# Packing one attention stream's queries and keys by DMA instead of TensorE, in a fused two-layer transformer kernel

### What is the reference?

```python
x = x + attention0(layernorm(x))   # 16 heads of width 8, softmax over 256 keys
x = x + moe_ffn(layernorm(x))      # 8 experts of hidden width 512, gates by 1.5-entmax
x = x + attention1(layernorm(x))   # 16 heads of width 8, rotary embedding, biases
x = x + gated_ffn(layernorm(x))    # silu(x wg) * (x wu), then wd; weights are integers / 127
```

```python
scores = einsum('bhtd,bhsd->bhts', q, k) / sqrt(8)
out = softmax(scores, -1) @ v
```

### Which lines change?

The stream (1, 1), attention 1 of sample 1, leaves `PACKED_BY_PE`, so its eight placing steps (`q10` to `q13`, `k10` to `k13`, two matmuls each) and their eight copies by ScalarE are gone, and the three DMAs of `pack_parts(1, 1)` come in their place. Before, its packed tile shared the buffer of stream (0, 1). Now it lies in the first 2048 columns of `w1_hi`, the high parts of the expert weights, which 16 chunks of sample 1's expert stage must have read before GpSimd clears them. Four of the 42 keep-busy matmuls, all among the first 18, are left out. All slot and bank tables were made anew.

```diff
-PACKED_BY_PE = [(0, 0), (1, 1)]
+PACKED_BY_PE = [(0, 0)]
...
-        pack = [pack0, [pack0[b] if (1, b) in PACKED_BY_PE else sb(f"pack1_{b}", [P, HG * 2 * T], F32R) for b in range(B)]]
+        pack1 = [sb("pack1_0", [P, HG * 2 * T], F32R), w1_hi[:, 0:HG * 2 * T]]
+        pack = [pack0, pack1]
...
             def clear_pack(l, b):
 
+                if (l, b) == (1, 1):
+                    pool.wait_ge(S["hidden_ready"], NCH * b + HG * 2 * T // P)
                 for w in range(2):
                     g.memset(by_side(l, b, w).bitcast(F32), -float(w)).then_inc(S["pack_cleared"][l][b], 1)
...
-WARM_AT = [35, 39, 56, 74, 91, 108, 126, 143, 160, 177, 195, 203, 212, 220, 238, 251, 255, 304, 593, 601, 659, 818, 822, 831, 969,
-    1409, 1452, 4013, 4053, 4136, 4165, 4270, 4358, 4471, 4943, 5291, 5374, 5460, 5527, 5531, 5540, 5548]
+WARM_AT = [35, 39, 56, 74, 91, 108, 126, 143, 160, 177, 195, 237, 245, 333, 610, 614, 676, 835, 839, 848, 985, 1452, 1456, 4033,
+    4267, 4287, 4321, 4378, 4382, 4501, 5027, 5309, 5366, 5633, 5637, 5645, 5654, 5663]
...
-SYNC_AT = {('pack1', 0): 3372, ('store', 0): 5394, ('store', 1): 5559}
+SYNC_AT = {('pack1', 0): 3397, ('pack1', 1): 4358, ('store', 0): 5470, ('store', 1): 5634}
...
-    (1, 0): [3533, 3538, 3755, 3760, 3925, 4035, 4074, 4291],
-    (1, 1): [4435, 4488, 4511, 4577, 4612, 4679, 4787, 4861],
+    (1, 0): [3591, 3596, 3775, 3780, 3963, 4060, 4072, 4355],
+    (1, 1): [4518, 4549, 4606, 4653, 4682, 4739, 4862, 4936],
```

More of the change, by code:

```diff
@@ L91 @@
     (0, 0): [4, 2, 0, 4, 4, 2, 4, 0],
[3 rows of a table removed]
[3 rows of a table added]
 }
 VALUES_AT = {
[L98 to L101, removed]
+    (0, 0): [744, 910, 1041, 1138],
+    (0, 1): [1296, 1386, 1530, 1664],
+    (1, 0): [4121, 4403, 4567, 4700],
+    (1, 1): [4880, 5075, 5093, 5152],
 }
@@ L105 @@
     (0, 0): [6, 1, 6, 6],
-    (0, 1): [5, 4, 1, 2],
-    (1, 0): [4, 6, 6, 6],
-    (1, 1): [6, 5, 3, 6],
+    (0, 1): [5, 4, 2, 1],
+    (1, 0): [5, 0, 7, 6],
+    (1, 1): [7, 4, 1, 6],
 }
 HIDDEN_AT = {
[4 rows of a table removed]
[4 rows of a table added]
 }
 HIDDEN_BANKS = {
-    (0,): [5, 4, 3, 6, 5, 3, 1, 7, 5, 3, 6, 5, 0, 1, 5, 0, 5, 6, 0, 5, 6, 3, 7, 3, 2, 5, 2, 3, 0, 1, 3, 7],
-    (1,): [5, 1, 3, 5, 1, 7, 6, 2, 0, 7, 4, 0, 7, 4, 4, 0, 7, 2, 6, 4, 5, 7, 6, 3, 5, 4, 5, 1, 6, 6, 7, 6],
+    (0,): [3, 4, 7, 0, 3, 5, 6, 5, 0, 2, 5, 0, 6, 4, 4, 5, 0, 7, 6, 7, 0, 4, 1, 0, 3, 7, 0, 6, 2, 1, 4, 5],
@@ L121 @@
+    (1,): [4, 5, 2, 7, 0, 0, 4, 7, 2, 3, 7, 2, 1, 6, 2, 3, 6, 3, 1, 7, 0, 5, 3, 4, 5, 0, 1, 4, 7, 7, 3, 2],
 }
 RESULTS_AT = {
[4 rows of a table removed]
[4 rows of a table added]
 }
 RESULT_BANKS = {
-    (0,): [2, 7, 4, 1, 1, 6, 4, 0],
-    (1,): [4, 3, 5, 0, 2, 3, 1, 0],
-}
-SINGLE_AT = {('P0xa', 0): 232, ('P0xb', 0): 242, ('P0k', 0): 264, ('P0q', 0): 286, ('P0v', 0): 308, ('k00', 0): 343,
[14 rows of a table removed]
-SINGLE_BANKS = {('P0xa', 0): 7, ('P0xb', 0): 1, ('P0k', 0): 6, ('P0q', 0): 7, ('P0v', 0): 3, ('k00', 0): 1, ('q00', 0): 0,
[12 rows of a table removed]
+    (0,): [3, 7, 2, 1, 2, 4, 3, 6],
@@ L165 @@
+    (1,): [5, 6, 5, 6, 2, 3, 1, 0],
+}
+SINGLE_AT = {('P0xa', 0): 232, ('P0xb', 0): 254, ('P0k', 0): 268, ('P0q', 0): 298, ('P0v', 0): 316, ('k00', 0): 347,
[13 rows of a table added]
+SINGLE_BANKS = {('P0xa', 0): 6, ('P0xb', 0): 3, ('P0k', 0): 0, ('P0q', 0): 5, ('P0v', 0): 1, ('k00', 0): 6, ('k03', 0): 3,
[11 rows of a table added]
 MAXIMA_AT = {
[4 rows of a table removed]
[4 rows of a table added]
 }
 PROBS_AT = {
[4 rows of a table removed]
[4 rows of a table added]
 }
 HEADS_AT = {
[L180 to L183, removed]
+    (0, 0): [789, 956, 1098, 1183],
+    (0, 1): [1402, 1431, 1593, 1709],
+    (1, 0): [4166, 4448, 4612, 4744],
+    (1, 1): [4936, 5146, 5157, 5197],
@@ L184 @@
 }
 RELUS_AT = {
[4 rows of a table removed]
[4 rows of a table added]
 }
 GATINGS_AT = {
-    (0,): [2121, 2146, 2171, 2269, 2535, 2620, 2718, 2802],
-    (1,): [2956, 3090, 3348, 3446, 3618, 3714, 3920, 4026],
-}
-SCALAR_AT = {('P0xa', 0): 251, ('P0xb', 0): 264, ('P0k', 0): 299, ('P0q', 0): 317, ('P0v', 0): 343, ('q00', 0): 379,
[10 rows of a table removed]
-VECTOR_AT = {('places', 0, 0): 237, ('places', 0, 1): 245, ('places', 0, 2): 253, ('places', 0, 3): 260, ('places', 0, 4): 276,
[3 rows of a table removed]
-    ('J0b', 0, 0): 1396, ('m03', 1, 0): 1438, ('Mxa', 0, 0): 1543, ('Mxb', 0, 0): 1551, ('Mxb', 0, 1): 1559, ('Mxa', 0, 1): 1567,
-    ('R', 0, 0): 1607, ('O0a', 1, 0): 1732, ('shift', 0, 0): 1739, ('O0a', 1, 1): 1756, ('O0b', 1, 0): 1776, ('O0b', 1, 1): 1803,
-    ('J0b', 1, 0): 1951, ('J0a', 1, 0): 2024, ('Mxa', 1, 0): 2357, ('Mxb', 1, 0): 2366, ('Mxb', 1, 1): 2374, ('Mxa', 1, 1): 2382,
-    ('R', 1, 0): 2446, ('shift', 1, 0): 2468, ('B2', 0, 0): 2486, ('P1q', 0, 0): 3192, ('P1q', 0, 1): 3208,
-    ('rope_low', 0, 0): 3284, ('P1k', 0, 0): 3298, ('P1k', 0, 1): 3314, ('rope_k', 0, 0): 3334, ('rope_low', 0, 1): 3370,
[8 rows of a table removed]
@@ L228 @@
-STATS_AT = {('0', 0, 0): 147, ('0', 0, 1): 155, ('0', 1, 0): 268, ('0', 1, 1): 284, ('M', 0, 0): 1405, ('M', 0, 1): 1413,
-    ('M', 1, 0): 2043, ('M', 1, 1): 2079, ('1', 0, 0): 2843, ('1', 0, 1): 2854, ('1', 1, 0): 4047, ('1', 1, 1): 4055,
-    ('F', 0, 0): 4985, ('F', 0, 1): 4993, ('F', 1, 0): 5262, ('F', 1, 1): 5282}
+    (0,): [2095, 2141, 2188, 2225, 2538, 2570, 2777, 2822],
+    (1,): [2972, 3078, 3286, 3452, 3676, 3743, 3917, 4045],
+}
+SCALAR_AT = {('P0xa', 0): 254, ('P0xb', 0): 276, ('P0k', 0): 311, ('P0q', 0): 329, ('P0v', 0): 346, ('q00', 0): 393,
[8 rows of a table added]
@@ new lines @@
+VECTOR_AT = {('places', 0, 0): 245, ('places', 0, 1): 253, ('places', 0, 2): 261, ('places', 0, 3): 294, ('places', 0, 4): 302,
[3 rows of a table added]
+    ('J0b', 0, 0): 1413, ('m03', 1, 0): 1464, ('Mxa', 0, 0): 1555, ('Mxb', 0, 0): 1563, ('Mxb', 0, 1): 1571, ('Mxa', 0, 1): 1579,
+    ('R', 0, 0): 1668, ('O0a', 1, 0): 1761, ('O0b', 1, 0): 1796, ('shift', 0, 0): 1803, ('O0b', 1, 1): 1829, ('O0a', 1, 1): 1849,
+    ('J0b', 1, 0): 1925, ('J0a', 1, 0): 2019, ('Mxa', 1, 0): 2406, ('Mxa', 1, 1): 2414, ('Mxb', 1, 0): 2422, ('Mxb', 1, 1): 2430,
+    ('B2', 0, 0): 2499, ('R', 1, 0): 2512, ('shift', 1, 0): 2534, ('P1q', 0, 0): 3270, ('P1q', 0, 1): 3307, ('P1k', 0, 0): 3323,
+    ('P1k', 0, 1): 3339, ('rope_k', 0, 0): 3359, ('rope_low', 0, 0): 3377, ('rope_low', 0, 1): 3395, ('B2', 1, 0): 3659,
[8 rows of a table added]
@@ L232 @@
+STATS_AT = {('0', 0, 0): 147, ('0', 0, 1): 155, ('0', 1, 0): 237, ('0', 1, 1): 269, ('M', 0, 0): 1421, ('M', 0, 1): 1429,
+    ('M', 1, 0): 2071, ('M', 1, 1): 2116, ('1', 0, 0): 2846, ('1', 0, 1): 2854, ('1', 1, 0): 4066, ('1', 1, 1): 4074,
+    ('F', 0, 0): 5052, ('F', 0, 1): 5060, ('F', 1, 0): 5337, ('F', 1, 1): 5357}
 APPLY_AT = {
     ('0', 0): [217, 227],
-    ('0', 1): [351, 382],
-    ('M', 0): [1474, 1484],
-    ('M', 1): [2240, 2290],
-    ('1', 0): [2916, 2929],
-    ('1', 1): [4126, 4136],
@@ L239 @@
-    ('F', 0): [5055, 5065],
-    ('F', 1): [5344, 5354],
+    ('0', 1): [341, 386],
+    ('M', 0): [1491, 1501],
+    ('M', 1): [2177, 2208],
+    ('1', 0): [2916, 2961],
+    ('1', 1): [4146, 4156],
+    ('F', 0): [5122, 5132],
+    ('F', 1): [5419, 5429],
 }
 ENTMAX_AT = {
-    (0,): [1615, 1618, 1625, 1742, 1750, 1764, 1772, 1783, 1791, 1799, 1939, 1947, 2032, 2040, 2051, 2059, 2067, 2075, 2104],
-    (1,): [2454, 2457, 2464, 2472, 2480, 2499, 2507, 2515, 2524, 2532, 2739, 2747, 2755, 2823, 2831, 2839, 2851, 2926, 2940],
-}
@@ L248 @@
-POOL_AT = {('values', 1): 26, ('top', 0): 45, ('pack0', 1): 81, ('root0', 0): 187, ('values', 0): 213, ('root0', 1): 316,
[3 rows of a table removed]
-    ('x2_bias', 1): 4153, ('x2_bias', 0): 4180, ('rope_q', 1): 4268, ('rootF', 0): 5025, ('rootF', 1): 5314}
-SYNC_AT = {('pack1', 0): 3372, ('store', 0): 5394, ('store', 1): 5559}
-WARM_AT = [35, 39, 56, 74, 91, 108, 126, 143, 160, 177, 195, 203, 212, 220, 238, 251, 255, 304, 593, 601, 659, 818, 822, 831, 969,
-    1409, 1452, 4013, 4053, 4136, 4165, 4270, 4358, 4471, 4943, 5291, 5374, 5460, 5527, 5531, 5540, 5548]
@@ L259 @@
-WARM_BANKS = [1, 7, 2, 3, 0, 6, 1, 5, 6, 6, 7, 2, 1, 7, 4, 3, 5, 0, 0, 1, 6, 7, 7, 7, 1, 1, 7, 1, 1, 3, 3, 1, 7, 4, 1, 7, 6, 1, 4,
-    2, 4, 7]
-PACKED_BY_PE = [(0, 0), (1, 1)]
+    (0,): [1768, 1771, 1778, 1807, 1815, 1825, 1837, 1845, 1857, 1865, 2005, 2013, 2027, 2035, 2043, 2051, 2059, 2067, 2079],
+    (1,): [2520, 2523, 2530, 2558, 2591, 2601, 2609, 2617, 2625, 2633, 2774, 2798, 2806, 2814, 2842, 2926, 2934, 2942, 2950],
+}
+POOL_AT = {('top', 0): 26, ('values', 0): 63, ('pack0', 1): 81, ('root0', 0): 187, ('root0', 1): 301, ('values', 1): 327,
[4 rows of a table added]
@@ L265 @@
+SYNC_AT = {('pack1', 0): 3397, ('pack1', 1): 4358, ('store', 0): 5470, ('store', 1): 5634}
+WARM_AT = [35, 39, 56, 74, 91, 108, 126, 143, 160, 177, 195, 237, 245, 333, 610, 614, 676, 835, 839, 848, 985, 1452, 1456, 4033,
+    4267, 4287, 4321, 4378, 4382, 4501, 5027, 5309, 5366, 5633, 5637, 5645, 5654, 5663]
```

(2 more changed lines are left out.)

### Where does the old version spend its time?

The page is one execution under the profiler, slowest core; times in us unless marked ns, Lnnn a source line. Parts: engine busy times, 40 slices in busy tenths (PEclk is TensorE's granted clock), DMA queues, the critical chain, the costliest instruction groups (busy, mean ns, idle before and its releaser), DMA issues.

```text
span 143.5 us, 3335 instructions; the slowest of 8 cores (142.7 to 143.5 us)
## 1 busy us (share of the span) xinstructions
PE 137.8 (96%) x1254; PEld 108.6 (76%) x1254; DVE 95.2 (66%) x257; ACT 88.2 (61%) x180; POOL 33.5 (23%) x40
## 2 busy tenths in 40 slices
PE   7999999999899999999999999999999999998994
PEld 2488555565469999999999999999766856555872
DVE  6668999887654087554372462768789799864861
ACT  3058948887696867635337546344754977898340
POOL 8410900062238946008010010000052000010100
DMA  4899999810000000000000006000000000000011
GB/s 112 143 288 329 295 230 289 295 39 0 0 7 0 0 0 5 0 0 5 0 0 2 5 0 219 0 7 0 0 0 5 0 0 5 0 0 5 0 37 37
DMA packets 4350, 8.45 MB, mean 59 GB/s; under 512 B 368, under 2 KB 2672, under 8 KB 4336
## 3 DMA queue, kind: packets, MB, share of 16 engines
q1 hardware_dynamic: 4336, 8.25, 19.9%
HBM read 6.41 MB, written 0.26 MB: 47 GB/s over the span
## 4 chain that ended last, share of the span: by engine, by line
PE 89%; DVE 5%; ACT 3%; issue 1%; DVEq 0%; ACTq 0%
PE pair L646 20%; PE pair L618 11%; PE pair L606 7%; PE pair L630 6%; PE pair L596 5%; PE pair L631 5%; PE pair L634 5%; PE pair L583 4%; DVE top L970 3%; PE pair L703 3%; PE pair L710 3%; PE pair L672 3%; PE pair L685 2%; ACT probs L762 2%; PE pair L738 2%; PE pair L694 2%
## 5 line engine op out<-in xcount | busy, mean ns | idle before, releaser
L762 ACT ACTIVATE hidden<-pair,second 128x256 f32<-128x256 f32 x64 | 28.6, 476 | 22.1 <-PE pair L634 16.5
L970 DVE TENSOR_REDUCE top<-pair 128x4 f32<-128x1024 f32 x32 | 38.2, 1220 | 5.0 <-PE pair L583 4.6
L762 ACT ACTIVATE probs<-pair 128x1024 f32<-128x1024 f32 x32 | 31.8, 1025 | 7.4 <-PE pair L596 7.2
L646 PE MATMUL pair<-w,hidden 128*128 128x128 f32 x256 | 34.9, 276 | 0.0
L646 PEld LDWEIGHTS pair<-w,hidden 128*128 128x128 f32 x256 | 31.7, 191 | 0.4
L630 PE MATMUL pair<-xM_hi,w_hi 128*128 128x256 f32 x64 | 21.8, 341 | 0.0
L634 PE MATMUL pair<-xM_lo,w_hi 128*128 128x256 f32 x64 | 18.0, 282 | 0.0
L631 PE MATMUL pair<-xM_hi,w_lo 128*128 128x256 f32 x64 | 18.0, 282 | 0.0
L618 PE MATMUL pair<-probs,val 128*32 128x256 f32 x256 | 16.8, 384 | 0.8 <-ACT probs L762 0.5
L984 DVE SCALAR_TENSOR_TENSOR x<-pair,gates,x 128x128 f32<-128x128 f32 x32 | 9.7, 346 | 10.9 <-PE pair L646 10.2
L606 PE MATMUL pair<-warm 128*128 128x512 bf16 x42 | 15.5, 461 | 1.0 <-DVE warm L1150 1.0
(11 more groups left out here) (118 smaller groups left out, 187.9 us busy)
## 6 DMA issues: line engine op xcount, KB each, us to landing
w<-in_w SPq DMA_DIRECT2D x8, 512.0 KB, 7.9
pack<-qk_parts SPq DMA_DIRECT2D x6, 256.0 KB, 2.8
third<-in_third SPq DMA_DIRECT2D x1, 898.0 KB, 10.8
wgu<-in_wgu SPq DMA_DIRECT2D x1, 384.0 KB, 9.8
first<-in_first SPq DMA_DIRECT2D x1, 256.5 KB, 4.6
x<-in_x SPq DMA_DIRECT2D x2, 128.0 KB, 3.4
out<-x SPq DMA_DIRECT2D x2, 128.0 KB, 1.9
wd<-in_wd SPq DMA_DIRECT2D x1, 192.0 KB, 10.2
```

The source lines that it names most:

```text
L646: last = mm(banks[WORK_BANKS["result", b, e][0]][:, tile * P:(tile + 1) * P], hidden[:, (NCH * b + c) % RING, tile * P:(tile + 1) * P], w2 ...
L762: return nc.scalar.activation(dst, src, func, **kw)
L970: v.tensor_reduce(top[b][:, g, :, columns_of].rearrange("p c j -> p j c"), pair_banks("score", l, b, g, p), AX, ALU.max).then_inc(S["max_d ...
```

### How fast was the old version?

| | us |
|---|---|
| time, median of 3 runs (145.31 to 145.64) | 145.37 |
| the profiled execution's own time | 145.29 |
| span of its slowest core | 143.5 |
| TensorE matmul busy (96%) | 137.8 |
| VectorE busy (66%) | 95.2 |
| ScalarE busy (61%) | 88.2 |
| GpSimd busy (23%) | 33.5 |

### What was predicted before the run?

VectorE, busy 5.62 of 6.00 us behind the last stream's first maxima, was taken to bound the end. First scores 1.8 us later, 0.3 us won back, start 0: 145.37 + 1.5 = 146.9 us, range 146.0 to 147.8 us.

### What happened to the run time?

The changed kernel takes 151.7 us (median of 4 runs, 150.22 to 153.02) against 145.39 us of the kernel before (145.31 to 145.64). The profiled execution took 153.02 us, with a span of 151.2 us on its slowest core.

What follows compares the result with a forecast made beforehand.

Steps and rivals of the forecast that it cites:

- TensorE's saving: Sample 1's attention 1: 16 placing matmuls removed, about 2.4 us of TensorE's chain; VectorE's nearly full stretch decides whether it pays.
- the 0.3 us that the prediction let it win back: Stretch from the last stream's first maxima on: VectorE, with little room, wins back perhaps 0.3 us of the delay.
- The delay of the first scores, +1.8 us less 0.3 us: Last stream: first scores about 114.5 us, maxima about 115.1 against 113.29 us, 1.8 us later; +1.5 us counted after winning back.
- The start, counted as 0, give or take 0.4 us: Ahead of the first transpose: 11 keep-busy matmuls instead of 14, up to 1.3 us less, but constants and placing offset it.
- The strongest way to the other side: Sample 0's last exponentials and ScalarE's freed time win back the tail's delay, start gives half of 1.3 us: 144.7 us; faster 0.07.

### Why the prediction had the direction and missed the size

**The main cause.** Moving the packing of the last stream from TensorE to DMA is what makes the kernel slower: alone, in the old tables and with all keep-busy matmuls, it took 151.27 us against 145.46 us, 5.8 us more, and the whole change took 6.3 us more (151.7 against 145.39 us). It has two parts. The queries and keys arrive later, so the last stream starts later. And TensorE, which has lost its placing matmuls and waits for the keys, has its granted clock halved from 2.4 to 1.2 GHz behind the wait on some cores of every execution, and the slowest core counts. With six keep-busy matmuls in those waits and the four early ones back, every clock was 1.000 and the changed kernel took 148.63 us, so about 3.1 us (151.7 - 148.63) go with the clock. The other 3.2 us are the waiting, with whatever the added matmuls cost. In the changed kernel itself the cores with a full clock had a median of 145.1 us against 142.9 us before. By that estimate the waiting alone is as little as 2.2 us, and the clock's share as much as 4.1 us. With the packing alone, nine keep-busy matmuls in the waits gave 148.44 us instead of 151.27 us, 2.8 us back, though 9 of 32 cores still lost their clock.

**What bounds the end.** The prediction said that TensorE's saving pays nothing, as VectorE, busy 5.62 of 6.00 us, sets the pace behind the first maxima. That does not follow for VectorE alone: in the same 6.00 us TensorE is busy 5.88 us, and which of the two sets the pace was not tried. The consequence holds on a core with a full clock: there the two are busy 5.60 and 5.91 of 6.00 us after the change, and from the first maxima to the end of the last exponentials it takes 15.19 us against 15.51 us before (129.85 - 114.66 and 128.60 - 113.09 on core 0). That is also the 0.3 us that the prediction let it win back.

**The delay of the first scores, +1.8 us less 0.3 us.** The prediction put the first scores 4.24 us behind the high keys, from sample 0 of one core. The mechanism was right, and its size a little low. In the changed kernel the distance was 4.26 to 4.67 us over the eight cores of the profiled execution, and in the kernel with the waits filled and the early matmuls back 4.4 to 5.8 us. A typical core with a full clock became 1.8 us slower with the packing alone and filled (144.7 against 142.9 us) and 2.2 us slower in the changed kernel (145.1 us, median of the 14 spans of 32 with a full clock). One core's value was taken for the time of eight, of which the slowest counts. The page "DMA: Bandwidth & Descriptors" of the Trainium skill, under "Anatomy of one DMA — SWDGE (gpsimd) path", fits about 2.0 us of fixed cost to a transfer that GpSimd issues, most of it for completion. The three here were issued by SyncE, in a row, and took 2.8 to 3.2 us (medians of the eight cores) from issue to landing for 256 KB each; no run here parts that in such shares.

**The step that failed.** The prediction took the missing placing matmuls for time saved on TensorE that merely pays nothing, and put the effect on its clock at nothing without a reason: every duration in the sum is one at the 2.4 GHz of the trace before. But that clock was granted to a TensorE busy 4.00 of 4.00 us; on core 3 after the change, with 2.80 of 4.00 us of work, the granted clock reads 0.90 and in the next 4 us 0.50, and 16 value matmuls went from 1.07 to 1.81 us. The removed work had a second use, and its removal was no saving but a cost of about 3 us: with keep-busy matmuls put into the waits, and nothing else changed, no core of the profiled execution fell there, against six of eight. The page "TensorE: Matmul & The Clock Gate" of the Trainium skill says under "What's actually happening" that "the default state is throttled, and activity releases the throttle". The trace agrees: on core 3 the granted clock goes from 1.00 to 0.50 behind a thinner stretch of work, TensorE is then busy without a break, and the clock is back some 13 us later. The same page of the Trainium skill, under "HAM oscillation — how this bites in real kernels", describes matmuls that wait for transfers between groups and run the next group at the low clock; here the 16 value matmuls, which took 1.81 us behind the transfers, are such a group.

**The start, counted as 0, give or take 0.4 us.** Leaving out the four early keep-busy matmuls alone gained 0.5 us (144.98 against 145.46 us, ratio 0.9965, interval 0.994 to 0.9989). In those ten runs every core had a clock of 1.000; one further run of that kernel took 160.16 us with clocks of 0.82 to 0.91 on four cores, and its cause is open. Within the whole change the clock also fell once at the start. On one of eight profiled cores the clock fell at about 12 us, behind a window in which TensorE was busy 1.18 of 2.00 us, and this core was the last to end (151.2 us). Whether the missing matmuls or the new order on VectorE did that was not settled.

**The strongest way to the other side** was that sample 0's exponentials fill the wait and win the delay back, 144.7 us. They did move into the wait, yet the filling was far too thin: between 112 and 116 us TensorE had 2.80 us of work on core 3, and no execution came near that time.

### What carries over to other kernels?

Before taking work off an engine, ask whether its being busy is itself of use: in this kernel, matmuls whose place was taken by a wait cost about 3 us by TensorE's clock, about as much as the wait itself. Where a wait on TensorE can't be avoided, fill it with keep-busy matmuls and look at the granted clock on every core, since one core of eight below 1.000 sets the time. And move work to DMA only where its latency (here 4.3 to 5.8 us from the operand to the first use, for three transfers) is covered by other work that is ready at that moment.

### What was not expected of the hardware?

- The waits ahead of a fall were short. On core 3 two idle stretches of 0.60 us and some thin packing around them were followed by 0.50 of clock, and with the packing alone and filled, waits for VectorE's maxima of 0.31, 0.62 and 0.27 us were followed by 0.56 on core 5. How thin the work was does not tell it alone. With the waits filled and the early matmuls back, core 4 was busy only 2.37 of 4.00 us and idle for 1.47 us at a stretch, and kept its clock; with the packing alone and filled, core 0 kept it with 1.85 of 3.00 us and core 5 lost it with 1.87.
- The mean clocks of the cores come in steps (0.988, 0.977, 0.966, 0.954), and the spans go with them: 145.9 us at 0.988, 147.6 us at 0.977 and about 149.5 us at 0.966 and 0.954 (medians of the changed kernel's four runs).
- Beside two GpSimd clears, 1.84 us together, a VectorE instruction on 128x2 elements took 1.48 us instead of 0.17 us. The page "SBUF — State Buffer" of the Trainium skill, under "SBUF: two separate sides", speaks of an SBUF port pair that GpSimd and VectorE, in some of its modes, share by an exclusive lock, held for a whole instruction. The trace agrees as far as VectorE's instruction ends (38.35 us) where the clears do (38.32 us); but it began in the first clear (36.87 us) and did not get through between the two (37.4 us). No run here shows in which mode it ran.
- The landing of the same three transfers scattered from core to core: with the waits filled and the early matmuls back, the first scores came 4.4 us behind the high keys on core 5 and 5.8 us on core 4. What makes them late on some cores stayed open.
